# Second feed-forward block of an 8-core layer kernel: up product for all tokens first, then the down product

### What is the reference?

```python
x = x + layernorm(block1(layernorm(x)))    # gated causal mixing, then a first FFN of width 3072
W1 = compose(fc1_logits, fc1_A, fc1_B)     # [1024, 4096]; compose: top-32 of 256 low-rank products, softmax weights
W2 = compose(fc2_logits, fc2_A, fc2_B)     # [4096, 1024]
h = gelu(layernorm(x) @ W1)                # the second block begins here
x = x + layernorm(h @ W2)
```

### What was edited?

W2's 16 composing jobs all store their results to `w2c_scr`. Then all 64 up jobs follow, in 4 groups of 1024 tokens by 16 blocks of features, with matmuls of 128x512; their gelu results go through three 4 KB tiles to a new DRAM tensor `g_scr` (128 x 131,072 bf16, 32 MB), in pieces of 512 B. All of W1 lies in SBUF for this. Then 16 down jobs of 256 tokens each run over all 4096 features (16 matmuls of 128x512 to a product), with all of W2 in SBUF and the gelu results loaded back in blocks of 2 MB. `ya_scr`, its stores and loads, and `add_pt` are gone; the last add of the residual goes from GpSimd to VectorE. In the composing stage the sums for W2's operands are cut in halves and placed earlier, and the products come in another order.

```diff
-    w2c_d = dint("w2c_scr", [128, 16 * D], BF16)
-    ya_d = dint("ya_scr", [S, D])
+    w2c_d = dint("w2c_scr", [128, 32 * D], BF16)
+    g_d = dint("g_scr", [128, 16 * 8192], BF16)
...
+    gst = [arena(f"gst{p}", 2048, BF16, 100 + 4 * p) for p in range(3)]
+    gT = [arena(f"gT{p}", 8192, BF16, (56, 28)[p]) for p in range(2)]
+    sG = [arena(f"sg{i}", 2048, BF16, 72 + 4 * i) for i in range(3)]
...
@@ block.sync
+            g5 = g_d.rearrange("p (j h i t) -> p j h i t", j=16, h=2, i=16)
+            def store_g(n):
+                e.wait_ge(*s_c11.at(17 + n))
...
+                G, i = n // 16, n % 16
+                e.dma_start(g5[:, 4 * G:4 * G + 4, :, i, :],
+                            gst[n % 3].rearrange("p (j h t) -> p j h t", j=4, h=2)).then_inc(s_gs[n % 3].sem, 16)
+            def load_g(b):
+                e.dma_start(gT[b % 2], g_d[:, b * 8192:(b + 1) * 8192]).then_inc(s_gl[b % 2].sem, 16)
...
+            load_xT(1)
+            for n in range(64):
+                G, i = n // 16, n % 16
+                store_g(n)
+                if i == 1 and G in (1, 2):
+                    e.wait_ge(*s_p4.at(quad(G, 0)))
+                    load_xT(G + 1)
...
+                if G == 3 and i in (4, 8, 12):
+                    load_w2(i // 4 - 1)
+                if n == 50:
+                    load_g(0)
...
+            for b in range(16):
+                if b + 2 < 16:
+                    e.wait_ge(*s_p3.at(81 + b))
+                    load_g(b + 2)
+                store_out(2 * b + 1, 2 * b + 1)
+                store_out(2 * b, 2 * b + 2)
@@ block.gpsimd
-                e.tensor_tensor(tile5(u), tile5(u), pt[u % 2], op=ALU.add).then_inc(*s_pa.up())
...
-                e.tensor_tensor(tile5(u), tile5(u), x1r[u % 2], op=ALU.add).then_inc(s_out, 1)
...
+            for n in range(NT):
+                u = n ^ 1
+                rstd1(mv2[u % 2], s_var5, n + 1, s_rs5)
@@ block.tensor
             prod1(0)
-            prod2(0)
-            e.wait_ge(s_yb, NT - 1)
-            prod1(1)
-            prod2(1)
             prod6(0)
             prod5(0)
+            prod2(0)
             prod7(0)
+            e.wait_ge(s_yb, NT - 1)
             for q in range(1, 16):
-                if q >= 2:
-                    prod1(q)
+                prod1(q)
                 prod6(q)
                 prod4(q - 1)
                 prod5(q)
                 prod3(q - 1)
-                if q >= 2:
-                    prod2(q)
+                prod2(q)
                 prod7(q)
...
-                prod(bX[J % 2], 256, wtile(w1r[0], i), xq[0], True, s_p1)
+                prod(bX[J % 2], 512, wtile(0, i), xop(G)[0], True, s_p1)
...
+            def down2(bank, lhs, rhs, first, done):
+                for i in range(16):
+                    mm = e.matmul(bank, lhs(i), rhs(i), start=(first and i == 0), stop=(i == 15), skip_group_check=not first)
+                mm.then_inc(*done.up())
...
+            for G in range(4):
+                for i in range(16):
                     quad1(G, i)
                     quad6(G, i)
-                    quad4(G, i - 1)
...
+            for b in range(16):
+                pair1(b)
+                if b == 0:
+                    quad4(3, 15)
+                    quad3(3, 15)
+                pair6(b)
+                pair2(b)
+                pair7(b)
+                pair5(b)
+                pair4(b)
+                pair3(b)
@@ block.vector
+            for b in range(16):
+                J = 80 + b
...
+                add_u(J)
+                if b:
+                    final(2 * b - 1)
+                    final(2 * b - 2)
+                add_w(J)
+                add_22(J)
+                if b + 1 < 16:
+                    sum_g(b + 1, 0)
+                    sum_g(b + 1, 1)
+                add_21(J)
+                stats5(2 * b + 1)
+                add_12(J)
+                if b + 1 < 16:
+                    sum_g(b + 1, 2)
+                    sum_g(b + 1, 3)
+                stats5(2 * b)
+            final(31)
+            final(30)
@@ block.scalar
+            for n in range(64):
+                copy_r(16 + n)
+                if n >= 1:
+                    gelu_rest(n - 1)
+                gelu_11(n)
```

More of the change, by code:

```diff
@@ L201, in build_program @@
[L201 to L208, removed]
@@ new lines, in build_program @@
+    w1pair = [[arena(f"w1p{k}_{i}", 4096, BF16, W1_AT[k] + 8 * i) for i in range(2)] for k in range(4)]
+    w1g = [[w1pair[k][i // 2][:, (i % 2) * 2048:(i % 2 + 1) * 2048] for i in range(4)] +
+           [arena(f"w1s{k}_{i}", 2048, BF16, W1_AT[k] + 16 + 4 * i) for i in range(3)] for k in range(4)]
+    w2g = [arena(f"w2g{k}", 8192, BF16, W2_AT[k]) for k in range(4)]
+    w2t = [[arena(f"w2t{k}_{i}", 2048, BF16, W2T_AT[k] + 16 + 4 * i) for i in range(3)] for k in range(4)]
+    xraw = [[arena(f"xraw{p}_{h}", 4096, BF16, (56, 112)[p] + 8 * h) for h in range(2)] for p in range(2)]
@@ L226, in build_program, with quad, pair_tile, xop @@
     tailb = [psD, psA[:, 0:512], psA[:, 512:1024]]
[L228 to L232, removed]
+    def quad(G, i):
+        return 16 + 16 * G + i
+    def pair_tile(b, h):
+        return pb[b % 3][:, h * 1024:(h + 1) * 1024]
     def cells(J):
[L236 to L243, removed]
+        if J < 80:
+            r, u, w = cr[J % 2], cu[J % 2], cw[J % 2]
+            if J < 16:
+                return [r, u, w] + [wst2[J % 2][:, i * 512:(i + 1) * 512] for i in range(1, 4)]
+            return r, u, w, u, r, w
+        a, b = pair_tile(J - 80, 0), pair_tile(J - 80, 1)
+        return b[:, 0:512], a[:, 512:1024], b[:, 512:1024], a[:, 512:1024], b[:, 0:512], b[:, 512:1024]
+    def xop(G):
+        (b11, b21), (b12, b22) = (((t[:, 0:2048], t[:, 2048:4096])) for t in xraw[G % 2])
+        return b11, b21, b12, b22, xt1[G % 2], xt2, xt4
+    def gpart(b, h, t):
+        return gT[b % 2][:, h * 4096:(h + 1) * 4096].rearrange("p (i m) -> p i m", i=16)[:, :, t * 128:(t + 1) * 128]
+    def w2part(k, m):
+        return w2g[k].rearrange("p (q m) -> p q m", q=4)[:, :, m * 512:(m + 1) * 512]
     def cbank(j):
@@ L426, in _, with load_w1 @@
                         store_x1(u)
[L427 to L436, removed]
+            def load_w1(k, h):
+                n = (0, 1, 4, 5)[k] + 2 * h
+                e.dma_start(w1pair[k][h], w1c_d[:, n * 4096:(n + 1) * 4096]).then_inc(s_wl[k].sem, 16)
@@ L444, in store_w2 @@
             def store_w2(q):
+                e.wait_ge(*s_c11.at(q + 1))
                 e.wait_ge(*s_c12.at(q + 1))
[L446 to L455, removed]
@@ L471, in store_out @@
                     load_x1r(u + 2)
-            def load_x1r(u):
-                e.dma_start(x1r[u % 2], x1_d[u * 128:(u + 1) * 128, :]).then_inc(s_x1r[u % 2], 16)
-            load_w1(0)
-            for q in range(8, 13):
+            for q in range(16):
                 store_w2(q)
[L479 to L495, removed]
+                if q == 3:
+                    store_x1(NT - 1)
+                    for p in range(2):
+                        e.wait_ge(s_x1s[p], 16 * 16)
+                        e.wait_ge(s_xns[p], 16 * 16)
@@ new lines, in _ @@
+                if 4 <= q < 8:
+                    load_w1((q - 4) // 2, q % 2)
+                if q == 8:
+                    load_xT(0)
+            e.wait_ge(*s_p3.at(16))
+            for h in range(2):
+                load_w1(2, h)
+            e.wait_ge(*s_p4.at(16))
+            for h in range(2):
+                load_w1(3, h)
+            load_xT(1)
[5 more added lines that the diff above has]
+                    load_xT(G + 1)
+                if n == 20:
+                    for p in range(2):
+                        e.wait_ge(s_w2s[p], 16 * 8)
+                    load_w2(3)
+                if G == 3 and i in (4, 8, 12):
+                    load_w2(i // 4 - 1)
+                if n == 50:
+                    load_g(0)
@@ L496, in _ @@
+            for p in range(3):
+                e.wait_ge(*s_gs[p].at(16 * len(range(p, 64, 3))))
+            load_g(1)
             for u in range(2):
                 load_x1r(u)
[L498 to L517, removed]
+            for b in range(16):
[4 more added lines that the diff above has]
+                store_out(2 * b, 2 * b + 2)
+            for b in range(13, 16):
+                e.wait_ge(s_os[b % 3], 32 * (b // 3 + 1))
@@ L630, in _ @@
                     gather_b2(4)
+                    gather_b2(5)
+                    e.wait_ge(s_f2, NT - 3)
+                    gather_b2(6)
+                    gather_b2(7)
                     gather_a2(0)
-                    for q in range(5, 8):
-                        gather_b2(q)
-                    gather_a2(1)
                 for i in range(4):
@@ L641, in _ @@
                             add_b2(u + 2)
+                    if g == NG - 1 and i == 0:
+                        e.wait_ge(s_f2, NT - 2)
+                        gather_a2(1)
             e.wait_ge(s_f2, NT)
```

(240 more changed lines are left out.)

472 lines of the change are left out of this document (156 added, 316 removed).

### What did one profiled run look like?

How to read it: one execution, slowest core, us unless ns; L and a number is a source line. 1 busy time by engine, 2 the same in 40 slices (tenths; PEclk the granted TensorE clock), 3 DMA queues, 4 the chain that set the end, 5 groups by cost and what they waited for, 6 DMA issues and landing times.

```text
span 2506.8 us, 38422 instructions; the slowest of 8 cores (2489.2 to 2506.8 us)
## 1 busy us (share of the span) xinstructions
PE 2206.9 (88%) x11972; PEld 1152.0 (46%) x11972; DVE 1533.8 (61%) x2671; ACT 871.3 (35%) x1443; POOL 525.4 (21%) x508
## 2 busy tenths in 40 slices
PE   2599999998399999999997789899999988888884
PEld 1244444443144444444443334566766555555551
DVE  5656666654366656665664444766666667777773
ACT  3443333324245434533453000233432223333331
POOL 1222121102022322232233111000000003433434
PEclk9789999999699999999998999999999999999997
DMA  6775444448934443444346546232122353444443
GB/s 186 186 209 132 117 131 126 102 105 243 233 100 127 135 131 110 130 132 134 84 155 181 138 76 113 56 68 76 60 63 73 118 152 102 127 141 120 120 134 118
DMA packets 215832, 316.18 MB, mean 126 GB/s; under 512 B 142545, under 2 KB 146641, under 8 KB 212561
## 3 DMA queue, kind: packets, MB, share of 16 engines
q1 hardware_dynamic: 196338, 248.69, 33.8%
q0 software_dynamic: 14688, 56.63, 11.9%
q10 hardware_dynamic: 4608, 8.39, 1.0%
HBM read 231.87 MB, written 88.08 MB: 128 GB/s over the span
## 4 chain that ended last, share of the span: by engine, by line
PE 75%; DVE 8%; DMA 6%; issue 5%; SPq 1%; ACT 1%; another core or an unknown queue 1%; POOL 1%; DVEq 0%; POOLq 0%; ACTq 0%
PE psC L890 12%; PE psA L890 12%; PE psD L768 7%; PE psC L849 7%; PE psB L864 6%; PE psA L864 6%; PE psD L890 5%; PE psE L890 5%; PE psB L693 4%; PE psA L693 4%; PE psD L849 3%; PE psE L849 3%; DMA h2T<-h2row 2%; DVE st L1108 1%
## 5 line engine op out<-in xcount | busy, mean ns | idle before, releaser
L768 PE MATMUL psD<-blk,resw 128*128 128x512 bf16 x880 | 213.5, 399 | 3.3 <-DMA blk<-b1t,idxu 2.4
L658 POOL TENSOR_TENSOR pb<-pb,pt 128x1024 f32<-128x1024 f32 x32 | 80.5, 2518 | 550.6 <-DVE pb L1453 507.3
L864 PE MATMUL psB<-w2a_b,mT 128*128 128x512 bf16 x768 | 172.7, 384 | 8.9 <-issue 8.8
L849 PE MATMUL psC<-h2T,w1a_b 128*128 128x512 bf16 x768 | 176.4, 383 | 3.4 <-DMA h2T<-h2row 3.4
L1410 DVE SCALAR_TENSOR_TENSOR prel<-prel 128x512 f32<-128x512 f32 x192 | 133.7, 715 | 66.9 <-ACT prel L1752 66.9
L864 PE MATMUL psA<-w2a_b,mT 128*128 128x512 bf16 x768 | 168.8, 379 | 1.3 <-ACT mT L1757 0.7
L768 PEld LDWEIGHTS psD<-blk,resw 128*128 128x128 bf16 x880 | 90.0, 103 | 116.9 <-issue 23.5
L693 PE MATMUL psB<-wo_b,hT 128*128 128x512 bf16 x512 | 120.0, 389 | 16.3 <-ACT wo_b L1615 16.3
L693 PE MATMUL psA<-wv_b,hT 128*128 128x512 bf16 x512 | 121.2, 392 | 10.3 <-ACT wv_b L1615 10.3
L864 PEld LDWEIGHTS psB<-w2a_b,mT 128*128 128x128 bf16 x768 | 75.8, 99 | 103.2 <-issue 14.8
L530 POOL TENSOR_TENSOR mva<-mva,powc 128x1 f32<-128x1 f32 x64 | 48.7, 761 | 353.3 <-DVE mva L1125 353.3
(11 more groups left out here) (292 smaller groups left out, 4409.2 us busy)
## 6 DMA issues: line engine op xcount, KB each, us to landing
xs<-x SPq DMA_DIRECT2D x32, 512.0 KB, 5.5
xb_scr<-xs SPq DMA_DIRECT2D x32, 512.0 KB, 3.0
xa<-xb_scr SPq DMA_DIRECT2D x32, 512.0 KB, 4.4
xr<-xb_scr SPq DMA_DIRECT2D x32, 512.0 KB, 4.1
xo<-x SPq DMA_DIRECT2D x32, 512.0 KB, 4.2
x_scr<-x SPq DMA_DIRECT2D x32, 512.0 KB, 4.9
ya_scr<-pb SPq DMA_DIRECT2D x32, 512.0 KB, 3.6
x1r<-x_scr SPq DMA_DIRECT2D x32, 512.0 KB, 5.1
```

The costliest lines, as they stand in the source:

```text
L658: e.tensor_tensor(tile5(u), tile5(u), pt[u % 2], op=ALU.add).then_inc(*s_pa.up())
L768: mm = e.matmul(cbank(j), resw[:, (i // 4) * 8192 + q * 512 + (i % 4) * 128:(i // 4) * 8192 + q * 512 + (i % 4 + 1) * 128], blk[n % 2][:, ...
L849: mm = e.matmul(fcb[j % 4], w1a_b[:, c * HA + fb * 128:c * HA + (fb + 1) * 128], h2T[g % 2][:, c * 512:(c + 1) * 512], start=(c == 0), sto ...
L864: mm = e.matmul(psAB[u % 2][:, n * 512:(n + 1) * 512], mT[:, fb * 512 + i * 128:fb * 512 + (i + 1) * 128], w2a_b[:, fb * 1024 + n * 512:fb ...
```

### What were the times without the change?

| | before |
|---|---|
| time, median of 3 runs | 2497.83 us (2497.47 to 2810.74) |
| the profiled execution's own time | 2508.32 us |
| its span (slowest core) | 2506.8 us; the cores 2489.2 to 2506.8 |
| TensorE matmul busy | 2206.9 us (88%) |
| VectorE, ScalarE, GpSimd busy | 1533.8, 871.3, 525.4 us |
| chain that ended last | PE 75%, DVE 8%, DMA 6%, issue 5% |

### What happened to the run time?

The kernel now needs 3.8% less time.

| | before | changed kernel |
|---|---|---|
| time, median | 2498.66 us | 2402.77 us (4 runs, 2401.44 to 2403.78) |
| ratio, 95% interval | | 0.9617 (0.9599 to 0.9636): faster |
| span of the profiled execution | 2506.8 us | 2401.9 us (core 1) |
| spans of the 8 cores | 2489.2 to 2506.8 us | 2352.0 to 2401.9 us |
| PE, DVE, ACT, POOL busy | 2206.9, 1533.8, 871.3, 525.4 us | 2173.4, 1415.3, 808.3, 369.2 us |

The forecast was 2,385 us in a range of 2,345 to 2,430. The second row of spans holds the surprise: the cores now lie 50 us apart. In each of the four executions two to four cores ended at 2,380 to 2,402 us and the others at 2,350 to 2,366; core 5 was among the late ones each time, the rest changed.

The account below looks back on a forecast made before the run. TensorE was taken as the bound from W2's composing to the end. Savings of 89 + 5 - 20 + 18 + 20 = 112 us gave 2,385 us, range 2,345 to 2,430, with 0.92 for faster by over 2%.

Parts of the forecast that it names:

- TensorE bounds the block, and 16 groups run at the pace of the old first pass, 49.1 us each: Up and down products: 785 us at pass 1's pace against 874, 89 less; wider up matmuls and fewer borders maybe 5 more.
- GpSimd's adds slow VectorE's sums and so TensorE, in the old second pass: Old pass 2: token sums of 2836 ns hold up a group's first product; groups take 59.0 us, against 49.1 in pass 1.
- the turn between the passes: Between the old kernel's two passes: it costs 58.50 us with 45.02 us of TensorE work.
- 20 us given back, 10 at the switch to the down products and 10 to stores behind transposes: New block: 10 us for W2's last sums behind the last up job, 10 for stores behind token transposes on one queue.
- Tail, 18 less: Kernel's end: 32.80 us becomes about 15, with one or two tiles added on VectorE, not four through GpSimd adds.
- Composing of W2, 20 less: W2's composing stage: earlier sums remove most of 16.8 us without TensorE work, and some at its start; 20 us less.
- The rival, 64 stores of 512 B pieces at 8 us each: Up half: gelu stores on one queue stretch jobs from 6.0 to 8 us, losing 128; about 2,510 us; no separate chance given.

### Why was the prediction right, and which term missed?

The forecast was 2,385 us, 112 less, and the kernel took 2402.8, 96 less (ratio 0.9617, 0.9599 to 0.9636). The main cause of the gain is that the up and down products run as one stream almost without holes: 878.0 us became 795.1 on the slowest core of the profiled executions, and the tail 12.5 instead of 34.9. GpSimd's adds in the old second pass account for 59 us of it: with them cut to one column the old kernel took 2441.5 us.

- **TensorE bounds the block, and 16 groups run at the pace of the old first pass, 49.1 us each: right.** The step was that the columns stay and the pace becomes the first pass's, 89 us less, 5 more for wider matmuls, and 20 given back: 74 net. Measured 83 (878.0 to 795.1). The down half had 0.6 us of idle time in 391, at granted clock 1.00.
- **GpSimd's adds slow VectorE's sums and so TensorE, in the old second pass: right, and tested, but with another product waiting.** With both adds cut to one column in the kernel before, a sum of 1024 bf16 elements went from 2836 to 684 ns, a group from 59.0 to 51.4 us, and the time from 2500.6 to 2441.5. That is 59 us, 47 of it in the products and 12 in the tail. The forecast had the first product of a group wait for the token sums; those waits were 1.9 us in all. What stood, 4.1 us in each of six groups, was the next-to-last down product: it waited for an add of VectorE that stood behind the three slowed sums, and behind the wait, at a granted clock of 0.58, 8 matmuls took 3.57 us in place of the usual 1.73. In the new kernel the adds of partial results are gone, and the sums of a down job are made a job ahead: with the residual's add put back on GpSimd its down jobs stayed at 24.17 us, and it took 2410.2 us. The other 36 us of the products were not tested one by one; the turn between the passes, with 13.5 us of idle time, is gone.
- **20 us given back, 10 at the switch to the down products and 10 to stores behind transposes: 13.4 us came, and only the first half in its place.** TensorE lost 12.8 us in the up half, 7.0 of it near the switch, where VectorE waited for loads of W2, and 5.8 at the start, for a load of W1. Each was issued under two jobs before VectorE's sum needed it, with VectorE's next add for an up job (`add_u`) behind that sum. The first store of gelu results did stand behind four transposes, some 9 us on the slowest core (ready at 1615.0, issued at 1624.0), but three tiles covered it: ScalarE waited for none, and the stores landed in 3.8 us.
- **Tail, 18 less: right.** 34.9 to 12.5 us is 22.
- **Composing of W2, 20 less: the step that failed.** Where nothing interfered it was more than that: 206 us on core 3, where the old kernel took 231.5 to 240.1 on its cores. But on the slowest core it took 245.0, and its first up product began at 1594.3 us, against 1593.9 on the slowest core before. The prediction looked for stores standing behind transposes on one queue, but in the up half, where they cost TensorE nothing. It happens during composing, which the prediction priced by TensorE's idle time alone: the change puts four transposes of 256 tokens between the ninth and the tenth store of W2's pieces. They held the queue 20.5 us on one core and 64.4 on another; the second is more than two piece tiles can cover, and TensorE stood 37.6 us. With plain loads in their place the kernel took 2362.9 to 2367.4 us, ratio 0.946 (0.9441 to 0.9479), every core composing in 202 to 207 us. So the block cost 38 us, and without it the sum would have erred the other way, by 20 us.
- **The rival, 64 stores of 512 B pieces at 8 us each: did not come, and its price was misread.** It rested on a row of four stores in 10.96 us. That row spans the waits between them; a single one of these stores held the queue 0.38 us (median of 32, at most 0.73). The up half took 405 us for 64 jobs, 6.3 us each.

What is shown of the hole: it comes from the transposes (plain loads remove it). Their effect goes two ways, about equal where the block is over 60 us: through the shared queue (with W2's stores from ScalarE's queue a block of 67.3 us cost TensorE 20.2 us, not 37.6), and through slower DMA on the other queues (in that block a store took 19.8 us to land and a weight gather 20.9, against 7.3 and 7.6 us with plain loads). That split rests on one profiled execution each. One transpose each behind composing jobs 4, 6, 8 and 10 won 15 us of the 38: no store was late, but weight gathers were, by 13.5 us on one core. What stays open is why the same four transposes take 20 us on one core and 64 on another, and why the cores that are hit mostly change from one execution to the next. One thing points at what runs beside them: the later sets of four in the changed kernel, with no more weight gathers to come, held the queue, on all eight cores, 17.6 to 21.7 us (the second set) and 9.8 to 13.0 us (the third and fourth). Composing without gathers was not tried.

The time is the slowest of eight cores. A delay of up to 39 us in composing (245.0 against 206.1 us) that meets two to four of them is in every execution's time; the mean core gained 127 us (the eight spans average 2370.0 us against 2497.4).

### What carries over to other kernels?

Price a change to a stage by what its one issuing queue must carry between two stores that buffers wait for, and not only by the engines' idle time: two tiles of 12 us each covered a 20 us block and not one of 44 or 64 us. Put DMAs of unsure length where no buffer's release stands behind them; moving the stores to another queue took back only some 18 us of a 37.6 us wait. Look at all cores, as the profile of one core can miss the hole. An elementwise add on an idle engine is not free if it slows another's work on the path; it is nearly so where that work is made a job ahead.

### What did the runs show of the hardware?

In pass 2 VectorE's adds of two SBUF operands slow down while GpSimd adds, and those with a PSUM operand do not. One stretch of pass 2 in the kernel before, VectorE and then GpSimd (start, time taken):

```profile
2109.74 2.83 DVE L1498 TENSOR_TENSOR xraw<-xraw 128x1024 bf16<-128x1024 bf16 x1
2112.49 0.67 DVE L1426 TENSOR_TENSOR pb<-pb,psA 128x512 f32<-128x512 f32 x1
2113.09 2.24 DVE L1501 TENSOR_TENSOR xq<-xraw,xq 128x1024 bf16<-128x1024 bf16 x1
2115.43 2.65 DVE L1503 TENSOR_TENSOR xq<-xraw,xq 128x1024 bf16<-128x1024 bf16 x1
```

```profile
2109.36 2.65 POOL L658 TENSOR_TENSOR pb<-pb,pt 128x1024 f32<-128x1024 f32 x1 [1.71 <-DVE pb L1453]
2111.98 2.80 POOL L663 TENSOR_TENSOR pb<-pb,x1r 128x1024 f32<-128x1024 f32 x1
2114.74 2.79 POOL L658 TENSOR_TENSOR pb<-pb,pt 128x1024 f32<-128x1024 f32 x1
```

Each sum from SBUF ends about when a GpSimd add ends (2112.57 and 2112.01, 2115.33 and 2114.78, 2118.08 and 2117.53), while the add with a PSUM operand took its usual 0.67 us in between. The Trainium skill, "SBUF — State Buffer", section "SBUF: two separate sides", has the two engines share a port pair by an exclusive lock for a whole instruction, the loser waiting in full; the starts and ends agree with that better than with a shared rate.

A transposing load of 256 x 1024 bf16 held the issuing queue for 1.9 us (the shortest of the changed kernel's 16 on core 1) to 30.8 us (the last of the four in the hole), while a plain load of the same bytes held it 0.7 us (four in 2.96).
